# Attention and expert layer: a reordered beginning, and the tile map computed with one tile on each partition

**Trace summary.** How to read it: one execution, slowest core, us unless ns; L and a number is a source line. 1 busy time by engine, 2 the same in 40 slices (tenths; PEclk the granted TensorE clock), 3 DMA queues, 4 the chain that set the end, 5 groups by cost and what they waited for, 6 DMA issues and landing times.

```text
span 1640.5 us, 32641 instructions
## 1 busy us (share of the span) xinstructions
PE 1552.2 (95%) x9600; PEld 1356.0 (83%) x9601; DVE 1165.5 (71%) x2417; ACT 753.0 (46%) x2001; POOL 502.4 (31%) x656
## 2 busy tenths in 40 slices
PE   6899999999999999999999999999983999999994
PEld 5689898988989898988989898988963878778883
DVE  5777776777768777777768677777765856666663
ACT  3455354535355353535445453535442634444442
POOL 2112121112212121122212111221203767666664
PEclk8999999999999999999999999999995999999997
DMA  9111110110111111110110111010304755566654
GB/s 323 33 39 40 45 58 32 45 51 32 45 39 38 45 58 38 38 51 32 45 45 34 49 51 48 29 51 19 102 32 160 204 106 102 104 105 114 114 102 78
DMA packets 71466, 113.77 MB, mean 69 GB/s; under 512 B 8336, under 2 KB 34192, under 8 KB 71440
## 3 DMA queue, kind: packets, MB, share of 16 engines
q0 software_dynamic: 18928, 39.66, 13.4%
q1 hardware_dynamic: 52512, 73.79, 13.3%
HBM read 76.92 MB, written 36.50 MB: 69 GB/s over the span
## 4 chain that ended last, share of the span: by engine, by line
PE 80%; issue 5%; DVE 4%; DMA 3%; POOLq 2%; POOL 2%; ACT 2%; DVEq 0%; ACTq 0%; SPq 0%
PE bank L629 22%; PE bank L630 21%; PE bank L631 21%; PE bank L763 4%; DMA rows_out<-ysb,ids 2%; PE bank L801 2%; PE bank L694 1%; PE bank L693 1%; PE bank L682 1%; PE bank L956 1%; DMA xg<-xn_rows,idg 1%; PE bank L673 1%; PE bank L672 1%; PE bank L792 1%; POOLq L1898 1%
## 5 line engine op out<-in xcount | busy, mean ns | idle before, releaser
L1018 ACT ACTIVATE tT_hi<-bank 128x512 fp32r<-128x512 f32 x256 | 152.4, 596 | 228.6 <-PE bank L763 167.4
L1034 ACT ACTIVATE probs<-probs,negmax 128x128 f32<-128x128 f32 x512 | 199.0, 391 | 98.3 <-DVE negmax L1299 96.8
L1842 POOL TENSOR_TENSOR rotc<-rotc,rots 128x256 f32<-128x256 f32 x64 | 47.2, 738 | 584.6 <-DVE rots L1344 584.6
L1259 DVE TENSOR_TENSOR tT_lo<-bank,tT_hi 128x512 fp32r<-128x512 f32 x256 | 174.1, 687 | 49.2 <-ACT tT_hi L1018 46.9
L629 PE MATMUL bank<-Bo_hi,tT_hi 128*128 128x512 f32 x512 | 205.0, 400 | 0.2 <-DVE tT_lo L1259 0.2
L630 PE MATMUL bank<-Bo_lo,tT_hi 128*128 128x512 f32 x512 | 202.4, 395 | 0.0
L631 PE MATMUL bank<-Bo_hi,tT_lo 128*128 128x512 f32 x512 | 202.1, 395 | 0.0
L1934 POOL DMA_INDIRECT rows_out<-ysb,ids x72 | 127.6, 1772 | 79.1 <-DMA rows_out<-ysb,ids 26.4
L630 PE MATMUL bank<-kvT_lo,q_abs 128*128 128x128 f32 x512 | 141.5, 276 | 0.0
L631 PE MATMUL bank<-kvT_hi,q_abs 128*128 128x128 f32 x512 | 140.7, 275 | 0.0
L1294 DVE SCALAR_TENSOR_TENSOR probs<-bank,rstd,outside 128x512 f32<-128x512 f32 x128 | 95.6, 747 | 52.9 <-PE bank L631 52.9
(11 more groups left out here) (246 smaller groups left out, 4463.2 us busy)
## 6 DMA issues: line engine op xcount, KB each, us to landing
xn<-x_t SPq DMA_DIRECT2D x16, 512.0 KB, 3.6
xin<-x SPq DMA_DIRECT2D x16, 512.0 KB, 4.3
x<-x SPq DMA_DIRECT2D x32, 256.0 KB, 2.5
rows_out<-x SPq DMA_DIRECT2D x32, 256.0 KB, 2.0
xn_rows<-xn SPq DMA_DIRECT2D x32, 256.0 KB, 2.0
wi<-L_ffn_wi SPq DMA_DIRECT2D x16, 512.0 KB, 4.5
xn<-ctx SPq DMA_DIRECT2D x15, 512.0 KB, 3.6
up_r<-W_up SPq DMA_DIRECT2D x4, 1024.0 KB, 13.4
```

The costliest lines, as they stand in the source:

```text
L1018: act.activation(dst, o[:, n0:n1], ACT.Copy).then_inc(hi_done, 1)
L1034: ins = act.activation(probs[:, h, :], probs[:, h, :], ACT.Exp, bias=negmax[:, h:h + 1], accum_out=rowsum[:, h:h + 1])
L1259: ins = dve.tensor_tensor(dst, o[p0:p1, n0:n1], hi_part.bitcast(F32), ALU.subtract)
L1842: pool.tensor_tensor(c_[:, :, 0:h], c_[:, :, 0:h], s_[:, :, h:R], ALU.subtract).then_inc(rot_done, 1)
```

**Timings so far.**

- median of 3 runs: 1651.88 us (1647.84 to 1655.28)
- profiled execution: 1642.21 us, span 1640.5 us
- PE, DVE, ACT, POOL busy: 95%, 71%, 46%, 31%
- mean granted clock: 0.979
- granted clock 20 to 30 us, 60 to 70 us: 0.67, 0.83
- PE busy 20 to 30 us, 60 to 70 us: 6.58 us, 6.52 us
- DVE busy 30 to 40 us: 9.45 us
- map on DVE: first instruction at 1238.65 us, last ends at 1250.06 us
- slot lists, from issue to landing: 2.8 us
- first matmul of the expert stage: 1255.68 us

**Computes.**

```python
# x: 32 x 128 x 512, ctx: 32 x 128 x 512, itok: 32 x 128 (all float32 but itok)
kv_c = ctx @ W_kvc                     # 128 wide
q_c = layernorm(x) @ W_dq              # 192 wide
q_nope, q_rope = q_c @ W_uq, rope(q_c @ W_qr)        # 16 heads, 128 and 64 wide
k_nope, v, k_rope = kv_c @ W_uk, kv_c @ W_uv, rope(kv_c @ W_kr)
scores = (q_nope . k_nope + q_rope . k_rope) / sqrt(192)
good = (k_ids <= itok) & (k_ids >= itok - 8)
x = x + (softmax(where(good, scores, -1e30)) @ v) @ W_o
xf = layernorm(x).reshape(4096, 512)
top_logits, top_idx = top_k(xf @ w_gate, 2)          # 8 experts
out = sum over the two experts e of a token:
      softmax(top_logits)[e] * ((silu(xf @ wi_0[e]) * (xf @ wi_1[e])) @ wo[e])   # 256 wide
x = x + out
```

**Modification.** It reorders the beginning on all engines: the rope weights are loaded ahead of the first up weights, and their split stands ahead of the first queries' low half on ScalarE and VectorE; the constants and the first mask go there too; the statistics of the first rows go from after "qa5" to ahead of "wa8"; "qa6" and "qa7" come together after "wb12"; TensorE enters the loop when the absorbed queries and banks 2, 3 and 4 are drained, where it waited for all six banks. And it computes the tile map with tile t on partition t, eight experts along the row, and turns the three columns of the result into rows by three matmuls against the identity.

```diff
-PRO_NAMES = """kv wm ... wa14 wa15 wb12 qa6 wb13 qa7 wb14 wb15"""
+PRO_NAMES = """kv wm ... wa14 wa15 wb12 qa6 qa7 wb13 wb14 wb15"""
@@ sync
+            load_rope()
             load_up(0)
-            load_rope()
             load_out(0)
@@ tensor, end of the beginning
-            for i in (6, 7):
-                fold_out(i + 6)
-                absorbed_first(i)
-            fold_out(14)
-            fold_out(15)
+            fold_out(12)
+            absorbed_first(6)
+            absorbed_first(7)
+            for h in (13, 14, 15):
+                fold_out(h)
             pe.wait_ge(consts_ready, 3)
             pe.wait_ge(kz_ready, 2)
-            for k in U_PRO.end:
+            for i in range(8):
+                wait_drained(pe, U_PRO, f"qa{i}", 0)
+            for k in (2, 3, 4):
                 pe.wait_ge(drained[k], U_PRO.end[k])
@@ tensor, before the expert stage
+            pe.wait_ge(map_made, 1)
+            for k in range(3):
+                ins = pe.matmul(ps[0][0:1, k * P:(k + 1) * P], t_map[:, k:k + 1], ident, start=True, stop=True, ...)
+            ins.then_inc(map_turned, 1)
             pe.wait_ge(map_ready, 1)
@@ scalar
             latents(u, 0)
-            q_high(u, 0)
-            hi(u, "kvc", 0, flat(kv_hi[:, :, :]), 0, GT)
             act.wait_ge(w_qr, 32)
             act.activation(wqr0_hi[:, :], wqr0_r[:, :], ACT.Copy).then_inc(hi_done, 1)
             act.activation(wqr1_st[:, :], wqr1_r[:, :], ACT.Copy).then_inc(hi_done, 1)
+            q_high(u, 0)
+            hi(u, "kvc", 0, flat(kv_hi[:, :, :]), 0, GT)
@@ vector, beginning
             latents_low(hs, u, 0)
+            constants()
+            weights_low("wqr0", ...).then_inc(rope_split, 1)
+            weights_low("wqr1", ...).then_inc(rope_split, 1)
+            mask(0, 0)
             q_low(hs, u, 0)
             keys_low(hs, u, 0, 0)
-            weights_low("wqr0", ...).then_inc(rope_split, 1)
-            weights_low("wqr1", ...).then_inc(rope_split, 1)
...
             folded_out(7)
+            stats_in(0)
             for h in (8, 9, 10, 11):
                 folded_up(h)
             for i in (2, 3, 4, 5):
                 folded_out(i + 6)
                 absorbed(hs, u, 0, i)
-            constants()
-            stats_in(0)
-            mask(0, 0)
             mask(0, 1)
@@ vector, tile map
-            tile_no = cst[0:1, C_TILE:C_END]
+            tile_no = cst[:, C_TILE:C_TILE + 1]
             dve.tensor_tensor(ends[:, :], begins[:, :], cnt_f[:, :], ALU.add)
-            chain(dve.tensor_tensor(t_ge[:, :, :], tile_no.unsqueeze(1).to_broadcast([1, E, AHEAD]),
-                                    by_tile(begins[:, :]), ALU.is_ge))
-            dve.tensor_reduce(t_exp[:, :], by_expert(t_ge), AX_X, ALU.add)
+            chain(dve.tensor_scalar(t_ge[:, :], begins[:, :], tile_no, None, ALU.is_le))
+            dve.tensor_reduce(t_exp[:, :], t_ge[:, :], AX_X, ALU.add)
...
-            dve.tensor_copy(col_of[:, :], t_col[:, :]).then_inc(map_ready, 1)
+            dve.tensor_scalar(t_map[:, 2:3], t_map[:, 2:3], float(PADCOL), None, ALU.min).then_inc(map_made, 1)
+            dve.wait_ge(map_turned, 1)
+            for k, to in enumerate((exp_of, wait_of, col_of)):
+                ins = dve.tensor_copy(to[:, :], ps[0][0:1, k * P:k * P + AHEAD])
+            ins.then_inc(map_ready, 1)
```

More of the change, by code:

```diff
@@ L59 @@
 PADCOL = E * SLOTS
-C_ID, C_COS, C_SIN, C_KPOS, C_TOK, C_IOTA8, C_PAD, C_TILE = (int(n) for n in np.cumsum(
-    [0, P, R, R, L + LOOKBACK, 4, 8, 1]))
-C_END = C_TILE + AHEAD
+C_ID, C_COS, C_SIN, C_KPOS, C_TOK, C_IOTA8, C_PAD, C_TILE, C_LANDED, C_END = (int(n) for n in np.cumsum(
+    [0, P, R, R, L + LOOKBACK, 4, 8, 1, 1, 1]))
+assert AHEAD <= P
 def constant_table():
@@ L82, in constant_table @@
     t[:, C_PAD] = T + p
-    t[:, C_TILE:C_END] = np.arange(AHEAD)
+    t[:, C_TILE] = p
+    t[:, C_LANDED] = 8 * (p + p % 2)
     return t, (p[:, None] < p[None, :]).astype(f32)
@@ L137 @@
     qt11 wa5 wa6 wa7 wb4 qa0 wb5 qa1 wb6 wb7 wa8 wa9 wa10 wa11 wb8 qa2 wb9 qa3 wb10 qa4 wb11 qa5 wa12 wa13
-    wa14 wa15 wb12 qa6 wb13 qa7 wb14 wb15""".split()
-PRO_SPLITS = """wkvc ctx x wdq kv qc kvc wqr0 wqr1 wa0 wa1 wa2 wa3 krt wb0 qt00 wb1 qt01 wb2 qt10 wb3 wa4
+    wa14 wa15 wb12 qa6 qa7 wb13 wb14 wb15""".split()
+PRO_SPLITS = """wkvc ctx x wdq kv wqr0 wqr1 qc kvc wa0 wa1 wa2 wa3 krt wb0 qt00 wb1 qt01 wb2 qt10 wb3 wa4
     qt11 wa5 wa6 wa7 wb4 qa0 wb5 qa1 wb6 wb7 wa8 wa9 wa10 wa11 wb8 qa2 wb9 qa3 wb10 qa4 wb11 qa5 wa12 wa13
-    wa14 wa15 wb12 qa6 wb13 qa7 wb14 wb15""".split()
+    wa14 wa15 wb12 qa6 qa7 wb13 wb14 wb15""".split()
 LAST_NAMES = [n for n in BODY_NAMES if n[:2] in OWN_KINDS]
@@ L316, in xattn_moe_program @@
         listed = sb("listed", [P, PADCOL + 1, 2], I32)
[L317 to L324, removed]
+        cnt_i = sb("cnt_i", [P, E], I32)
+        cnt_f = sb("cnt_f", [P, E], F32)
+        begins = sb("begins", [P, E], F32)
+        ends = sb("ends", [P, E], F32)
+        t_ge = sb("t_ge", [P, E], F32)
+        t_at = sb("t_at", [P, 2, E], F32)
+        t_exp = sb("t_exp", [P, 1], F32)
+        t_beg = sb("t_beg", [P, 1], F32)
+        t_end = sb("t_end", [P, 1], F32)
+        t_new = sb("t_new", [P, 1], F32)
+        t_map = sb("t_map", [P, 3], F32)
         exp_of = sb("exp_of", [1, AHEAD], I32)
         col_of = sb("col_of", [1, AHEAD], I32)
-        t_new = sb("t_new", [1, AHEAD], F32)
-        t_even = sb("t_even", [1, AHEAD], F32)
         wait_of = sb("wait_of", [1, AHEAD], I32)
@@ L332, in xattn_moe_program @@
         wos = sb("wos", [P, E * WO], F32)
-        t_ge, t_at = (wi[0:1, EARLY * WI + i * E * AHEAD:EARLY * WI + (i + 1) * E * AHEAD].bitcast(F32)
-                      .rearrange("p (e t) -> p e t", e=E) for i in range(2))
         xg = [[sb(f"xg{s}{k}", [P, D], F32) for k in range(2)] for s in range(2)]
@@ L408, in xattn_moe_program @@
         map_step = sem("map_step")
+        map_made = sem("map_made")
+        map_turned = sem("map_turned")
         map_ready = sem("map_ready")
@@ L999, in pair @@
                     turn_inner(s, i + 1)
+            pe.wait_ge(map_made, 1)
+            for k in range(3):
+                ins = pe.matmul(ps[0][0:1, k * P:(k + 1) * P], t_map[:, k:k + 1], ident, start=True, stop=True,
+                                skip_group_check=True)
+            ins.then_inc(map_turned, 1)
             pe.wait_ge(map_ready, 1)
@@ L1195, in _ @@
                 folded_up(h)
[L1196 to L1200, removed]
+            folded_out(12)
+            absorbed(u, 0, 6)
+            absorbed(u, 0, 7)
+            for h in (13, 14, 15):
+                folded_out(h)
             with act.Fori(0, G - 1) as g:
@@ L1619, in _ @@
             latents_low(hs, u, 0)
+            constants()
+            weights_low("wqr0", wqr0_lo[:, :], wqr0_r[:, :], wqr0_hi[:, :]).then_inc(rope_split, 1)
+            weights_low("wqr1", wqr1_st[64:P, :], wqr1_r[64:P, :], wqr1_st[64:P, :]).then_inc(rope_split, 1)
+            mask(0, 0)
             q_low(hs, u, 0)
             keys_low(hs, u, 0, 0)
-            weights_low("wqr0", wqr0_lo[:, :], wqr0_r[:, :], wqr0_hi[:, :]).then_inc(rope_split, 1)
-            weights_low("wqr1", wqr1_st[64:P, :], wqr1_r[64:P, :], wqr1_st[64:P, :]).then_inc(rope_split, 1)
             folded_up(0)
@@ L1661, in _ @@
                 folded_up(h)
[L1662 to L1666, removed]
+            folded_out(12)
+            absorbed(hs, u, 0, 6)
+            absorbed(hs, u, 0, 7)
+            for h in (13, 14, 15):
+                folded_out(h)
             dve.wait_ge(spare_st, 16)
@@ L1682, in chain @@
                 dve.wait_ge(map_step, n[0])
-            chain(dve.tensor_scalar(cnt_f[:, :], base[0:1, :], float(P - 1), None, ALU.add))
+            chain(dve.tensor_scalar(cnt_f[:, :], base[:, :], float(P - 1), None, ALU.add))
             chain(dve.tensor_copy(cnt_i[:, :], cnt_f[:, :]))
@@ L1694, in _ @@
                                         ALU.add, ALU.max))
-            tile_no = cst[0:1, C_TILE:C_END]
[L1697 to L1701, removed]
-            dve.tensor_tensor(ends[:, :], begins[:, :], cnt_f[:, :], ALU.add)
-            chain(dve.tensor_tensor(t_ge[:, :, :], tile_no.unsqueeze(1).to_broadcast([1, E, AHEAD]),
-                                    by_tile(begins[:, :]), ALU.is_ge))
@@ L1707, in _ @@
-            dve.tensor_reduce(t_exp[:, :], by_expert(t_ge), AX_X, ALU.add)
[L1708 to L1711, removed]
+            tile_no = cst[:, C_TILE:C_TILE + 1]
+            dve.tensor_tensor(ends[:, :], begins[:, :], cnt_f[:, :], ALU.add)
@@ new lines, in _ @@
+            chain(dve.tensor_scalar(t_ge[:, :], begins[:, :], tile_no, None, ALU.is_le))
+            dve.tensor_reduce(t_exp[:, :], t_ge[:, :], AX_X, ALU.add)
+            dve.tensor_tensor(t_at[:, 0, :], t_ge[:, :], begins[:, :], ALU.mult)
+            chain(dve.tensor_tensor(t_at[:, 1, :], t_ge[:, :], ends[:, :], ALU.mult))
```

(21 more changed lines are left out.)

**Predicted.** TensorE was taken to bound the kernel almost everywhere. Terms 4.5 + 2.7 + 1.3 - 0.3 + 1.3 + 1.1 = 10.6 us, less about one for collisions: 1651.9 - 9.5 = 1642.4 us, between 1637 and 1650 us.

**Effect.** Run time went down by 0.78%.

| | before | after |
|---|---|---|
| median | 1647.84 us (1645.35 to 1655.28, 5 runs) | 1637.52 us (1635.03 to 1637.80, 5 runs) |
| ratio | | 0.9922, 95% interval 0.9895 to 0.9948 |
| profiled execution, span | 1642.21 us, 1640.5 us | 1637.57 us, 1635.8 us |
| first query matmul | 16.15 us | 18.15 us |
| first scores | 73.01 us | 65.58 us |

By the ratio the kernel is faster by 0.78%, which is 12.9 us of 1647.84 us (8.6 to 17.3 us by the interval); the two medians lie 10.3 us apart. Its own times lie within 2.8 us of each other, those of before within 9.9 us. The profiled execution of before was faster than every one of its five timed runs: its expert stage, from the first up matmul to the end of the span, took 1640.5 - 1260.33 = 380.2 us, and 385.8 us after.

A forecast was written before the change was run, and what follows sets the result against it.

The forecast's parts named there:

- the start of the sum: Whole kernel: the time before the change, taken as 1651.9 us, from which 9.5 us was subtracted.
- Faster: Whole kernel: chance 0.56 of faster by over 0.5%, 0.40 of within 0.5%, 0.04 of slower.
- First stall: Beginning, ahead of the first rotary product: 3.42 us stall goes, plus about 1.1 us at low clock; 4.5 us in all.
- The danger named: Beginning: rope weights land only near 21.7 us, the first stall stays, later ones shift; time about 1651 us.
- Second stall: Ahead of absorbed queries of heads 12 and 13: 2.7 us of 3.48 us, plus 1.3 us clock, less 0.3 us statistics.
- Entry into the loop: Before the first scores: the 1.88 us wait for the last folded output is cut by 1.3 us.
- new collisions: Whole kernel: about one us taken off the 10.6 us sum, leaving 9.5 us.
- Map: Tile map on VectorE: ends about 5 us sooner, but GpSimd waits for the slot lists; only 1.1 us comes off.

**Why the prediction had the direction and undersized the gain.**

**The main cause.** The gain is the reordered beginning's. With the old map and the new beginning the kernel took 1636.83 us, ratio 0.9923 (0.9900 to 0.9946) to the kernel before; the full change gave 0.9922 (0.9895 to 0.9948); with the new map alone it took 1648.15 us beside 1648.74 us, ratio 1.0008 (0.9984 to 1.0031). TensorE, the engine that bounds the kernel, stood still three times in the beginning for VectorE, and the new order took 3.42, 2.81 and 1.88 us of idle time out, against 1.8 us more of waits for GpSimd's rotary sums. From the first query matmul to the first scores it takes 47.4 us instead of 56.9 to 57.9 us; the 3 to 4 us beyond the 6.3 us of idle time go with the granted clock, which stood at 0.67 from 20 to 30 us and 0.83 from 60 to 70 us and is now 0.80 and 1.00.

**Forecast and measured size.** The forecast was 1642.4 us, 9.5 us under a median of 1651.88 us. Measured were 1637.52 us, in the lower end of the range of 1637 to 1650 us. **The first step that failed is the start of the sum:** 1651.88 us was the median of three executions between 1647.84 and 1655.28 us. With two more it came to 1647.84 us (1648.74 us in 17 runs on another occasion, 1651.52 us in 15 on a third). So of the reduction to 1642.4 us only 5.4 us were left, against a measured 12.9 us by the ratio and 10.3 us by the medians. The reduction itself, forecast as 9.5 us, lies inside the interval of 8.6 to 17.3 us. Faster was right; the gain was undersized, most of it by that start, the rest by the terms that follow. The costs given for them are read from one profiled execution each; in the whole time none of the parts put back singly is clear of the noise.

**First stall (forecast 4.5 us: the stall and the low clock behind it).** Right in mechanism. Putting the rope weights back behind the queries cost 3.9 us of the beginning; a stall of 3.57 us and a granted clock of 0.67 from 20 to 30 us, where it is 0.80 with the change, came back with them. The danger named, that the rope weights land only near 21.7 us, didn't come: ScalarE copied them at 17.27 us. They weren't late before either; issued at 9.1 and 10.5 us, they had landed by 18.7 us, and ScalarE touched them at 21.72 us. On the clock the Trainium skill, "TensorE: Matmul & The Clock Gate", section "What's actually happening", says that "the default state is throttled, and activity releases the throttle". The trace agrees in that the matmuls after this idle time ran at 1.2 GHz (granted clock 0.50 from 26 to 30 us in the kernel before, 1.00 there with the change). The low clock ahead of it, behind 3.7 us of idle time before the first query matmul, stayed in both kernels.

**Second stall (forecast 2.7 + 1.3 - 0.3 = 3.7 us: VectorE's constants, statistics and first mask ahead of the absorbed queries of heads 12 and 13).** Right. With these three put back it cost 4.1 us, and the stall rose from 0.67 to 3.47 us.

**Entry into the loop (forecast 1.3 us of the 1.88 us wait before the first scores): the second step that failed, an undersized term.** The wait went altogether, and with the old end of the beginning put back alone the first scores stand 2.1 us later. The three parts add up, 3.9 + 4.1 + 2.1 = 10.1 us, to the 9.4 to 10.5 us that the beginning lost; the prediction's terms for it summed to 9.5 us. The prediction then took about one off for new collisions. Those that the runs showed are the longer waits for GpSimd's rotary sums, which are inside the 3.9 us, and 0.65 us in the first gathers, told below under the map.

The term also left out the clock of the loop. In the profiled execution with the old end of the beginning the clock fell just behind the 1.88 us wait and stayed at 1.2 GHz for about 20 us of the scores, and from the first scores to the map it took 1174.6 instead of 1164.6 us. That the wait is its cause isn't shown: two other profiled executions with the same wait kept the full clock behind it. The runs of that kernel spread from 1632.9 to 1652.6 us, where five of the changed kernel lie between 1635.0 and 1637.8 us.

Whether such falls of the clock also stand behind the rest of the measured 12.9 us stays open. The kernel before has the same wait and a wide spread (1643.9 to 1654.5 us in 17 runs), but no slow run of it was profiled, and in the one that was the clock was full from 72 us to the end of the loop. The traces account for 10.6 us: so much shorter is the span of the changed kernel (1635.8 us) than that of the kernel with the new map alone (1646.4 us), and 9.3 us of it lie ahead of the first scores (65.58 against 74.89 us). The loop took 1164.6 and 1164.4 us, the expert stage from its first up matmul 385.8 and 386.3 us. The interval of the ratio reaches down to 8.6 us, so the beginning alone can also be all of it.

**Map (forecast 1.1 us, the lists being the bound).** Right that the lists bound it: VectorE's part went from 11.41 to 7.07 us, and only 1.9 us of these 4.3 us reached GpSimd, which then waited for the slot lists. That is 0.8 us more than forecast. 0.5 us of it is that the lists were issued sooner as well, 6.95 us instead of 7.43 us behind the map's first instruction: GpSimd's last store of list entries took 0.96 us, and 1.43 us beside the old map. On the way to TensorE some of it was lost again, since the first gathers now run closer behind the requests for the first expert output weights: 5.15 us from GpSimd's first copy of indices to the first token matmul instead of 4.50 us, and 4.55 us with these weights requested later. In the kernel's time no part of it could be measured.

The time of the map's instructions follows the elements on one partition, not the whole tile. The first row is the compare in the kernel before, the other two are the compare and a product in the changed kernel:

```profile
1241.36 0.77 DVE L1705 TENSOR_TENSOR wi<-cst,begins 1x608 f32<-1x608 f32 x1
...
1233.12 0.26 DVE L1709 TENSOR_SCALAR t_ge<-begins,cst 128x8 f32<-128x8 f32 x1
...
1233.56 0.16 DVE L1712 TENSOR_TENSOR t_at<-t_ge,ends 128x8 f32<-128x8 f32 x1
```

The Trainium skill, "VectorE: DVE Perf Modes", section "The TRN2 errata — SBUF-src ops pay a fixed extra latency per instruction", has (N + 151) / 0.96 ns for a float32 tensor_tensor add. Worked out from the page that is an estimate of 0.79 us for 608 and 0.17 us for 8 elements; the two tensor_tensor rows, a compare and a product, agree with 0.77 and 0.16 us.

**What to carry to other kernels.**

Look for the idle time of the helper engine just ahead of the idle time of the bounding engine: here VectorE waited 4.80 us and then made TensorE wait 3.42 us for work whose inputs had landed 3 us before it was begun, and moving that work up was worth about 3.9 us of the beginning, where a map 4.3 us faster gave nothing measurable. Price idle time of TensorE also by the clock of the stretch behind it, which the trace shows, and look at more than one execution: here one of three with the same short wait lost 10 us more. Take the start of a sum from enough runs: three runs of a kernel whose times spread over 10 us put it 4 us off. Before a chain is made shorter, find what arrives second: a map that ended 4.3 us sooner brought 1.9 us to its first reader and nothing that could be measured in the end.

**What the runs showed of the hardware.**

A wait of 1.88 us ahead of a dense stretch was followed in one execution by some 20 us at 1.2 GHz although TensorE had no idle time in them (of 66 to 87 us it was busy for 19.56 us, and the other 1.44 us are the end of the wait), and the loop was 10 us longer. Two other executions with the same wait kept a clock of 1.00 behind it, and so did all five profiled executions without it. The Trainium skill, "TensorE: Matmul & The Clock Gate", section "What's actually happening", calls the number of slow matmuls at the start of a kernel "run-variable". Two executions of the same beginning agree: the first query matmul took 0.39 us in one and 0.58 us in the other, and ScalarE had the queries 4.38 and 5.53 us after its start.

Weights loaded early for a later use are not free for small gathers in flight: three requests of 512 KB issued 0.4 us behind the lists made the first gathered tile reach TensorE 0.6 us later than without them. Requesting them later cost more, 9.2 us in one wait, as the next up weights, requested behind them, then came 7.5 us later.
